# Fifteen gathers for a fifth head of each tile, its last row copied by SP and ScalarE, and diagonals made on VectorE

### Which function is being tuned?

```python
def _pk(x, Wq_pk, pk_keys):
    q = (x @ Wq_pk).reshape(b, n, P, HEADS, DIM_KEY).transpose(2, 0, 1, 3, 4)
    sim = jnp.einsum('pbnhd,pkhd->pbnhk', q, pk_keys)
    scores, idx = jax.lax.top_k(sim, PK_TOPK)                 # 16 of 128, for both halves
    index = (idx[0][..., :, None] + idx[1][..., None, :] * NUM_KEYS).reshape(b, n, HEADS, 256)
    score = (scores[0][..., :, None] + scores[1][..., None, :]).reshape(b, n, HEADS, 256)
    final_scores, pk_idx = jax.lax.top_k(score, FINAL_TOPK)   # 16 of 256
    return softmax(final_scores), jnp.take_along_axis(index, pk_idx, axis=-1)
...
ind = indices + offsets[None, None, :, None]
k = jnp.einsum('bnhk,bnhkd->bnhd', kv_scores, keys_table[ind])
v = jnp.einsum('bnhk,bnhkd->bnhd', kv_scores, values_table[ind])
sim = jnp.where(causal, jnp.einsum('bihd,bjhd->bhij', q, k), neg)
out = jnp.einsum('bhij,bjhd->bhid', softmax(sim), v)
return out.transpose(0, 2, 1, 3).reshape(b, n, HEADS * DIM) @ Wo
```

### Which lines change?

Five heads of a tile (1, 3, 4, 6, 7) instead of four have 15 gathers. Of the last row of such a head SP copies 72 positions (88 before) and ScalarE twice 28 (twice 20 before); that is 360 and 280 copies per tile where there were 352 and 160. ScalarE's second pass stands at the start of its step, ahead of the softmax exponential; the first stays behind it. The diagonals of a unit are made by VectorE in one multiplication of 128 x 1024 elements, from a copy of the identity in PSUM, between the maximum and its sum of 8 rows. VectorE picks for unit c+5 in step c and packs for unit c+4 before that; the candidate exponential goes to the end of ScalarE's step.

```diff
--- before.py
+++ after.py
@@ -33,12 +33,13 @@
 DVE_ROWS = 8
 PE_ROWS = TOPK - DVE_ROWS
 PREP_AHEAD = 4
-SCORES_AHEAD = 5
+PICK_AHEAD = PREP_AHEAD + 1
+SCORES_AHEAD = PICK_AHEAD + 1
 NUM_KV = NUM_KEYS * NUM_KEYS
 PAD_TILES = 3
-LATE_HEADS = (1, 3, 5, 7)
-SP_ROWS = 88
-ACT_ROWS = ((88, 20), (108, 20))
+LATE_HEADS = (1, 3, 4, 6, 7)
+SP_ROWS = 72
+ACT_ROWS = ((72, 28), (100, 28))
 LATE = TOPK - 1
 SP_LOAD = 32
 ROW_BYTES = 4 * 2 * P
@@ -186,6 +187,7 @@
         bank = [ctx.enter_context(nc.psum_tensor(f"bank{i}", [P, SEQ], f32)) for i in range(8)]
         ps_scores, ps_sim, ps_probs_t, ps_att, ps_turn, ps_y = (bank[i] for i in (0, 3, 4, 5, 6, 7))
         ps_kv, ps_part = bank[1], bank[2]
+        ps_ident = bank[2][:, 2 * P:3 * P]
 
 
 
@@ -422,21 +424,14 @@
                 act.wait_ge(best_ready, u + 1)
                 act.activation(sum_exp[:, :], cand[:, 0, :], ACT.Exp, bias=neg_best[:, :]).then_inc(exp_ready, 1)
 
-            def make_diags(h, j, first, last):
-                for k in range(first, last):
-                    one = act.activation(diags[:, j, k, :], ident[:, :], ACT.Copy,
-                                         scale=weight[:, h, DVE_ROWS + k:DVE_ROWS + k + 1])
-                if last == PE_ROWS:
-                    one.then_inc(diags_ready, 1)
-
-            def fetch_late_rows(b, c):
-
+            def fetch_late_rows(b, c, part):
+
+                first, count = ACT_ROWS[part]
                 for u in range(UNITS):
-                    for j, (first, count) in enumerate(ACT_ROWS):
-                        if u % HEADS in LATE_HEADS and c == max(u - (PREP_AHEAD - 1), 0) + j:
-                            act.wait_ge(late_index_ready, late_count(b * TILES + u // HEADS, u % HEADS))
-                            act.sem_inc(act_gate, 1)
-                            fetch_rows(act, u % HEADS, first, count)
+                    if u % HEADS in LATE_HEADS and c == max(u - (PREP_AHEAD - 1), 0) + part:
+                        act.wait_ge(late_index_ready, late_count(b * TILES + u // HEADS, u % HEADS))
+                        act.sem_inc(act_gate, 1)
+                        fetch_rows(act, u % HEADS, first, count)
 
             make_fold()
             evacuate_fold()
@@ -455,43 +450,40 @@
             front_x2_t(0, 0)
             copy_scores(0, 0)
             copy_scores(1, 1)
-            for u in range(PREP_AHEAD):
+            for u in range(PICK_AHEAD):
                 candidate_exp(u)
                 if u + 2 < SCORES_AHEAD:
                     act.wait_ge(weights_ready, u + 1)
                     copy_scores(u + 2, u % 2)
-            make_diags(0, 0, 0, PE_ROWS)
 
             with act.Fori(0, BATCH) as b:
                 for c in range(UNITS + 1):
                     s = b * UNITS + c
                     ti, h, j = c // HEADS, c % HEADS, c % 2
-                    hn, jn = (c + 1) % HEADS, (c + 1) % 2
+                    jn = (c + 1) % 2
                     if c < UNITS:
-                        act.wait_ge(weights_ready, s + 2)
+                        act.wait_ge(weights_ready, s + 1)
+                        act.sem_inc(act_gate, 1)
                         act.wait_ge(combined, s + RING)
-                        make_diags(hn, jn, 0, 2)
+                        act.sem_inc(act_gate, 1)
+                        fetch_late_rows(b, c, 1)
                     if c > 0:
                         keys = ((c - 1) // HEADS + 1) * P
                         act.wait_ge(max_ready, s)
                         act.activation(probs[:, 0:keys], ps_sim[:, 0:keys], ACT.Exp, bias=neg_max[:, jn:jn + 1],
                                        accum_out=prob_sum[:, jn:jn + 1]).then_inc(probs_exp, 1)
                     if c < UNITS:
-                        make_diags(hn, jn, 2, 5)
                         if h == 0:
                             front_y(b * TILES + ti + 1)
                         if h == 1:
                             front_root(b * TILES + ti + 1)
                         if h == 2:
                             front_x2_t(b * TILES + ti + 1, (ti + 1) % 2)
-                        fetch_late_rows(b, c)
+                        fetch_late_rows(b, c, 0)
                     if c > 0:
                         act.wait_ge(probs_turned, s)
                         act.activation(probs_t[:, 0:keys], ps_probs_t[:, 0:keys], ACT.Copy).then_inc(probs_t_ready, 1)
                     if c < UNITS:
-                        candidate_exp(s + PREP_AHEAD)
-                        make_diags(hn, jn, 5, PE_ROWS)
-
                         act.wait_ge(combined, s + RING + 1)
                         act.activation(k_now[:, :], ps_kv[:, 0:P], ACT.Copy, scale=weight_rsum[:, h:h + 1])
                         act.activation(v_store[:, h, ti, :], ps_kv[:, P:2 * P], ACT.Copy,
@@ -505,6 +497,7 @@
                         act.activation(k_store[:, h, ti * P:(ti + 1) * P], ps_turn[:, 0:P], ACT.Copy)
                         act.activation(q_t[:, j, :], ps_turn[:, P:2 * P], ACT.Copy,
                                        scale=float(P) ** -0.5).then_inc(kq_ready, 1)
+                        candidate_exp(s + PICK_AHEAD)
 
 
         @block.tensor
@@ -602,8 +595,11 @@
                 if u > 0:
                     pe.wait_ge(scores_ready, u)
                 score(u, u, 0)
-            for u in range(PREP_AHEAD):
-                turn_late_index(0, u)
+                if u >= 2:
+                    pe.wait_ge(scores_ready, u + 1)
+                    turn_late_index(0, u - 2)
+                    if u - 2 in LATE_HEADS:
+                        pe.wait_ge(late_index_ready, late_count(0, u - 2))
             pe.wait_ge(attn_w_in, 32)
 
             def combine(c, first, last):
@@ -850,6 +846,13 @@
                 own.wait()
                 v.reciprocal(weight_rsum[:, h:h + 1], weight_sum[:, :]).then_inc(weights_ready, 1)
 
+            def make_diags(h, j):
+
+                shape = [P, PE_ROWS, P]
+                v.tensor_tensor(out=diags[:, j, :, :], in0=ps_ident.unsqueeze(1).to_broadcast(shape),
+                                in1=weight[:, h, DVE_ROWS:TOPK].unsqueeze(2).to_broadcast(shape),
+                                op=ALU.mult).then_inc(diags_ready, 1)
+
             def copy_late_index(t, h):
                 if h in LATE_HEADS:
                     dve.wait_ge(late_turned, late_count(t, h))
@@ -910,6 +913,11 @@
                 pick_sums(u)
                 pack_and_sort(u, u)
                 copy_late_index(0, u)
+            pick_halves(PREP_AHEAD, PREP_AHEAD % 2)
+            pick_sums(PREP_AHEAD)
+            own.add(v.tensor_copy(ps_ident, ident[:, :]))
+            own.wait()
+            make_diags(0, 0)
             dve.wait_ge(mask_made, 2)
             own.restart()
 
@@ -943,6 +951,7 @@
                                         negate=True).then_inc(max_ready, 1)
                         copy_late_index(b * TILES + (c + PREP_AHEAD - 1) // HEADS, (c + PREP_AHEAD - 1) % HEADS)
                     if c < UNITS:
+                        make_diags((c + 1) % HEADS, (c + 1) % 2)
                         if h == 1:
                             if c > HEADS:
                                 finish_tile(ti - 1, (ti - 1) % 2)
@@ -954,9 +963,9 @@
                     if c > 0:
                         finish_softmax(jp, tp)
                     if c < UNITS:
-                        pick_halves(s + PREP_AHEAD, (c + PREP_AHEAD) % 2)
-                        pick_sums(s + PREP_AHEAD)
                         pack_and_sort(s + PREP_AHEAD, (c + PREP_AHEAD) % HEADS)
+                        pick_halves(s + PICK_AHEAD, (c + PICK_AHEAD) % 2)
+                        pick_sums(s + PICK_AHEAD)
                     else:
                         finish_tile(TILES - 1, (TILES - 1) % 2)
                         dve.sem_inc(dve_gate, 1)
```

### What did one profiled run look like?

One profiled execution on the slowest core, in us unless ns is written; L12 is line 12 of the kernel. 1 busy time (PEld: TensorE's weight loads), 2 busy tenths in 40 slices (PEclk: granted clock), 3 DMA queues, 4 the chain that ended last, 5 costly groups with the idle time before them and its releaser, 6 DMA issues.

```text
span 10142.7 us, 162963 instructions
## 1 busy us (share of the span) xinstructions
PE 5170.6 (51%) x18398; PEld 3792.0 (37%) x18398; DVE 6526.0 (64%) x31599; ACT 2916.2 (29%) x9670; POOL 7515.6 (74%) x7945
## 2 busy tenths in 40 slices
PE   6554554544555545444455545455455454554555
PEld 3333333333333333333333333333333333333333
DVE  5666666666666666666666666666666666666666
ACT  3232322222222222222222222222222232322222
POOL 2777777777777777777777777777777777777776
PEclk8676776766767677676776767677676676767767
DMA  2333333333333333333333333333333333333333
GB/s 58 111 110 110 110 110 110 110 110 110 110 110 110 111 110 110 110 110 110 110 110 110 110 110 110 110 110 110 110 110 110 110 110 110 110 110 110 110 110 102
DMA packets 476349, 1101.56 MB, mean 109 GB/s; under 512 B 162352, under 2 KB 220336, under 8 KB 475056
## 3 DMA queue, kind: packets, MB, share of 16 engines
q0 software_dynamic: 380928, 1040.70, 35.5%
q1 hardware_dynamic: 73616, 38.31, 1.4%
q10 hardware_dynamic: 20640, 11.58, 0.5%
HBM read 1085.74 MB, written 4.19 MB: 107 GB/s over the span
## 4 chain that ended last, share of the span: by engine, by line
POOL 74%; issue 24%; PE 1%; POOLq 0%; DVE 0%; ACT 0%; DMA 0%; DVEq 0%; ACTq 0%
POOL big L336 74%; PE bank L544 0%; PE bank L571 0%; PE bank L555 0%; POOLq L330 0%; DMA keys_sb<-keys_t 0%; POOLq L333 0%; POOLq L331 0%; PE bank L518 0%; ACT big L384 0%; PE bank L526 0%; DVE h_stats L730 0%; DVE v_store L719 0%; POOLq L327 0%; PE bank L611 0%
## 5 line engine op out<-in xcount | busy, mean ns | idle before, releaser
L336 POOL DMA_INDIRECT big<-table,row_index x7936 | 7514.4, 947 | 2606.5 <-issue 2606.2
L611 PE MATMUL bank<-big,diags 128*128 128x256 f32 x8192 | 3071.5, 539 | 3671.3 <-DMA big<-table,row_index 3549.0
L611 PEld LDWEIGHTS bank<-big,diags 128*128 128x128 f32 x8192 | 2199.1, 283 | 4373.7 <-issue 3467.7
L490 ACT ACTIVATE probs_t<-bank 128x512 f32<-128x512 f32 (+3 forms) x512 | 224.1, 438 | 5396.9 <-PE bank L636 3955.5
L864 DVE SCALAR_TENSOR_TENSOR bank<-big,weight,bank 128x256 f32<-128x256 f32 x3072 | 1505.0, 490 | 107.9
L427 ACT ACTIVATE diags<-ident,weight 128x128 f32<-128x128 f32 x4104 | 1349.5, 391 | 40.1 <-issue 40.1
L819 DVE SCALAR_TENSOR_TENSOR code<-sum_exp,picked 128x54 int32<-128x54 int32 x516 | 113.1, 219 | 1628.3 <-ACT sum_exp L423 1620.0
L652 PE MATMUL bank<-probs_t,v_store 128*128 128x128 f32 x2560 | 448.5, 313 | 396.2 <-ACT probs_t L490 396.1
L652 PEld LDWEIGHTS bank<-probs_t,v_store 128*128 128x128 f32 x2560 | 400.0, 216 | 509.5 <-ACT probs_t L490 492.8
L621 PE MATMUL bank<-k_store,q_t 128*128 128x512 f32 (+3 forms) x1024 | 468.2, 544 | 139.4 <-ACT q_t L506 126.7
L636 PE MATMUL bank<-ident,probs 128*128 128x128 f32 x1280 | 272.9, 318 | 404.5 <-DVE probs L934 404.5
(11 more groups left out here) (124 smaller groups left out, 7775.2 us busy)
## 6 DMA issues: line engine op xcount, KB each, us to landing
big<-table SPq DMA_DIRECT2D x22528, 1.0 KB
big<-table ACTq DMA_DIRECT2D x10240, 1.0 KB
big<-table,row_index POOLq DMA_INDIRECT x7936, 3.7
x_in<-x SPq DMA_DIRECT2D x67, 64.0 KB
v_store<-x SPq DMA_DIRECT2D x16, 256.0 KB, 2.8
out<-result SPq DMA_DIRECT2D x64, 64.0 KB, 1.9
k_store<-adj SPq DMA_DIRECT2D x1, 1024.0 KB, 12.0
diags<-wqpk_t ACTq DMA_DIRECT2D x1, 512.0 KB, 8.5
```

The costliest lines, as they stand in the source:

```text
L336: pool.indirect_dma_start(out=rows[:, h % RING, k, :], out_offset=None, in_=table, in_offset=bass.IndirectOffsetOnAxis(ap=row_index[:, h, ...
L611: mm(ps_kv[:, 0:2 * P], diags[:, c % 2, k, :], rows[:, (c % HEADS) % RING, DVE_ROWS + k, :], start=(k == 0), stop=False)
```

### How long did it take before?

| | |
|---|---|
| time before, median of 3 runs | 10150.58 us (10149.99 to 10151.39) |
| the profiled execution's own time | 10144.5 us |
| its span | 10142.7 us |
| granted TensorE clock, mean | 0.706 |
| busy share PE / DVE / ACT / POOL | 51% / 64% / 29% / 74% |
| DMA, mean | 109 GB/s |
| chain that ended last | POOL 74%, issue 24%, PE 1% |
| longest idle stretch of POOL, ahead of the first gather | 186.2 us |
| diagonals on ACT (L427) | 1349.5 us, 4104 instructions of 391 ns |

### Did it help?

Slower: a run takes 6.0% more time than it did.

The changed kernel takes 10759.98 us (median of four runs, 10756.45 to 10764.01) against 10150.79: slower by a ratio of 1.060, interval 1.0587 to 1.0614. 64 gathers are gone, and the kernel lost 609 us.

A forecast was written before the change was run, and what follows sets the result against it. It took ScalarE's in-order loop as the bound: 158 us a tile against GpSimd's 154, with 22 us of pile-up and 2 of draining 656 a batch, 10500 for 16, plus about 220 around the loop: 10720 us, range 10380 to 10980.

The forecast's parts named there:

- The gain of 64 fewer gathers is 80 us: On GpSimd, a gather costs 1.252 us, so 64 fewer are worth 80 us, which would give 10070 us.
- A pass of 28 copies takes about 11 us: On ScalarE, a pass of 20 rows takes 6.39 us, beginning 1.6 us after the exponential; 28 take an estimated 11.
- ScalarE's list decides, as it gets 280 copies per tile: In-order ScalarE gets 280 instead of 160 row copies per tile, losing the gain: 158 us against GpSimd's 154.
- Steps take 19.5 us with a second pass alone, 15.5 with a first, 25 with both, 158 a tile, 656 a batch: ScalarE's loop: 3 x 19.5 + 3 x 15.5 + 2 x 25 + 3 = 158 us a tile; 656 a batch.
- the first term: ScalarE's loop, unit with only a second pass: 19.5 us, three per tile.
- the second: ScalarE's loop, unit with only a first pass: about 15.5 us, three per tile.
- The start of a batch, 22 us and 2 for draining: At each batch's start two further passes pile up, 22 us; draining adds some 2 net.
- A step with a first pass alone takes 15.5 us, as ScalarE has no diagonals to make: On ScalarE, such a unit goes from 13.1 us between q_t copies to about 15.5, without its diagonals.
- The second pass, now ahead of the softmax exponential, closes a loop through VectorE of 19.5 us: Pass, softmax exponential, VectorE's pick and candidate exponential wait in turn: 11 + 0.6 + 7.5 + 0.4 = 19.5 us.
- The way to the other side: passes of 9 us, with the index load hidden: Rival: with 9 us passes ScalarE's loop stays within GpSimd's, four units of buffering absorb long units, 10070 us; faster 0.19.

### Why was the prediction right, and where its steps were off?

The prediction was 10720 us, slower, with a range of 10380 to 10980; the kernel took 10759.98, 6.0% longer than before.

The main cause is the amount of work in ScalarE's in-order list. It issues 280 row copies per tile instead of 160, and the loop of one unit through ScalarE, VectorE and TensorE became longer than the gathers that it feeds on. GpSimd's gathers for a tile take 154 us. In one batch near 5000 us the four tiles take 183.6, 157.6, 160.8 and 156.5 us by ScalarE's timeline, 658.5 together, against the 621 of a batch before; the first is the longest, with two passes in the first step of a batch, behind the drain of the one before, and three in the second. With 20 instead of 28 copies in each pass, 16 positions of each of the five heads left out, and all else of the change kept, the kernel took 10063.94 us (one run) beside 10142.0 for the one before. Two runs with other passes agree. With 26 copies in each pass, the second pass starting at position 100, a pass was 0.39 us shorter, and the kernel was 254 us faster than the changed one (640 x 0.39 = 250). With 26 copies and the second pass starting at position 98, a slow index load held second passes up by 3.4 us while first passes got 0.4 us shorter, and the kernel was 907 us slower (320 x 3.0 = 960).

Point by point:

- *The gain of 64 fewer gathers is 80 us.* Right. With ScalarE's passes cut to 20 copies, 78 us were measured. A gather holds GpSimd 946 to 947 ns in every run, and about 0.30 us pass between two.
- *A pass of 28 copies takes about 11 us.* Right: 10.9 from the start of the candidate exponential to that of the softmax exponential (5079.93 to 5090.84), 1.9 us of it load of the indices, 9.0 us of issue, 0.32 us a row.
- *ScalarE's list decides, as it gets 280 copies per tile.* Right. 280 copies are 90 us of a tile's 158, and none of it counts as busy in the profile, where ScalarE's busy share fell from 29% to 17%, with its diagonals gone, while it became the limit. The Trainium skill, DMA: Bandwidth & Descriptors, section Issuing engines are not separate DMA queues, says that issuing from several engines saves only the sequencer's time, "which is usually small relative to the DMA itself". For a single copy no row here shows how the two compare; added up, this trace shows an issue time that isn't small: ScalarE's issuing holds 48% of the chain that ended last.
- *Steps take 19.5 us with a second pass alone, 15.5 with a first, 25 with both, 158 a tile, 656 a batch.* The sums hold, the terms only in part. From one candidate exponential to the next the steps take 18.8, 17.0 and 25.9 us; from one q_t copy to the next, in the second tile of a batch, 17.5 to 18.0, 17.3 to 17.7 and 25.7 to 25.9. By either measure the first term was too long, by 0.7 to 2.0 us, and the second too short, by 1.5 to 2.2 us, and there are three of each in a tile: that the tile's sum fits is in part luck. The start of a batch, 22 us and 2 for draining, is right: its first tile is 25 us longer than the mean of the other three.
- *A step with a first pass alone takes 15.5 us, as ScalarE has no diagonals to make.* Mis-sized: the gap from q_t copy to pass didn't shrink without them but grew from 3.4 us to 4.9 (5123.67 to 5128.54). The candidate exponential now stands in it and waits 0.67 us, and the index load lies open. In the kernel before, that load ran from 5238.72 to 5240.16 us, beside three diagonals, and the copies began 0.27 us after the last of these:

```profile
5239.00 0.97 ACT L427 ACTIVATE diags<-ident,weight 128x128 f32<-128x128 f32 x3
```

- *The second pass, now ahead of the softmax exponential, closes a loop through VectorE of 19.5 us.* The loop is there: from one candidate exponential to the next it took 18.8 us in such a step, and VectorE waited 1357.5 us in all for the softmax exponential. But it adds little to ScalarE's own list, as ScalarE in its turn waited only 221.8 us in all for VectorE's pick. And as a reason for the loss the place of the pass fails. With the second pass put back behind the exponential the kernel took 11094.98 us, ratio 1.0941 to the kernel before, 344 us further from it than with the change. Ahead of the exponential the pass runs while TensorE and VectorE make the scores and their maximum; behind it, ScalarE first waits for the maximum (1.88 us in one step) and then holds up the rest. Shorter steps with one pass were paid for by longer ones with two, 30.9 for 25.7 and 28.2 for 25.9 us in one tile.
- *The way to the other side: passes of 9 us, with the index load hidden.* It didn't come: in four of five passes the copies began 1 us or more after ScalarE's last computation in front of them had ended, with a median over all passes of 1.59 us; in the kernel before, the median was 0.28 us. That GpSimd sets the end once the passes are short enough is what the run with 20 copies shows.

The rest of the change helped. The row split alone, in the kernel before, took 11177.11 us (one run), 1035 more than the kernel before. With the diagonals on VectorE, the later candidate exponential and the earlier second pass, 426 us of that come back: 344 by the place of the second pass, so some 80 by the others together. What each of those is worth was not measured.

### What carries over to other kernels?

An engine that issues DMAs from its own list pays for them in that list, as ScalarE does here, and the profile's busy share doesn't show it: add count x issue time, and the loads of the indices, to the engine's step before moving work to it. When one engine is relieved, set its time per tile beside that of the whole loop behind it, pile-ups at loop boundaries included; here one gather a tile, 5 us a batch, saved on GpSimd stood against a loop that made the batch 37 us longer. A wait with a large total isn't a cause yet: the wait on the exponential looked like one, and removing the pass from that place made the kernel slower. And work taken off an engine gives back less than its busy time where it ran beside something else, as the diagonals did beside the index loads.

### What was not expected of the hardware?

The time to load row indices into ScalarE's registers hangs on how many and from where: 20 took 1.43 us (with 20 copies in each pass), 28 took 1.90, 26 took 2.12, and 26 from position 98 instead of 100 took 5.74. The last is three times the load of 28. Nothing but that start differs between the kernels with 26 copies from position 100, 10498.23 us, and from position 98, 11657.83 us (one run), the slowest of the study. Positions 72, 92 and 100 are multiples of four and 98 isn't, as 20 and 28 are and 26 isn't; that this is the rule was not tested further.
